# Routed experts on 128-row tiles of sorted tokens, in a fused attention and feed-forward kernel

## The diff under test

Each expert's weights are kept apart. Tokens are sorted by expert: for each expert `xs` in DRAM has a region of 1,024 rows, cleared at the start of the last attention by copies within DRAM. When attention ends, the two chosen experts of each token and its rank within each are found (batches 0 to 6 together, then batch 7), a table of 31 tiles of 128 rows (expert, first row) is made, and GpSimd scatters the normalised tokens to their rows by indirect DMA. Meanwhile the shared expert runs as 16 units (8 batches by 2 halves of 176 columns). Then come 31 tiles, whose expert and row are loaded from the table into registers; a tile's rows are loaded by SyncE, with seven loads issued before the first store, and its result is stored to `ye`. Last, GpSimd gathers two result rows per token and VectorE adds them with their weights.

```diff
+    HB = IE // 2
+    EXPERTS = 2 * PAIRS
+    MAXT = 2 * T // P + NE - 1
+    REGION = T
+    SHARED = 2 * NB
...
+        xs = nc.dram_tensor("xs", [NE * REGION + P, D], F32).ap()
+        zeros = nc.dram_tensor("zeros", [REGION, D], F32).ap()
+        ye = nc.dram_tensor("ye", [MAXT * P, D], F32).ap()
...
+            sp.wait_ge(sem["consts_ready"], 3)
+            sp.dma_start(zeros.rearrange("(p r) d -> p (r d)", p=P), w_lo[:, NCH - 2:NCH].rearrange("p c k n -> p (c k n)").bitcast(F32)).then_inc(sem["zero_copied"], 16)
...
+            def clear(e):
+                sp.dma_start(xs[e * REGION:(e + 1) * REGION].rearrange("(q r) d -> q (r d)", q=P),
+                             zeros.rearrange("(q r) d -> q (r d)", q=P)).then_inc(sem["zero_copied"], 16)
+
+            sp.wait_ge(sem["zero_copied"], 16)
+            for e in range(NE):
+                clear(e)
+            sp.dma_start(xs[NE * REGION:NE * REGION + P], zeros[0:P]).then_inc(sem["zero_copied"], 16)
...
+            sp.dma_start(x_all[:, 0:NB - 1], x_v[:, 0:NB - 1]).then_inc(sem["x_all_loaded"], 16)
+
+            def load_rows(i):
+                if i >= 4:
+                    sp.wait_ge(sem["rT_mm"], i - 3)
+                row = sp.value_load(tile_i[0:1, 1, i:i + 1], min_val=0, max_val=NE * REGION)
+                sp.dma_start(xt[:, i % 4], xs[bass.ds(row, P)]).then_inc(rows_loaded[i % 4], 16)
+
+            def store_rows(i):
+                sp.wait_ge(sem["y_done2"], NB + i + 1)
+                sp.dma_start(ye[i * P:(i + 1) * P], ys[:, i % 4]).then_inc(y_stored[i % 4], 16)
+
+            sp.wait_ge(sem["table_done"], 1)
+            sp.wait_ge(sem["zero_copied"], 16 * (NE + 2))
+            sp.wait_ge(sem["x_scattered"], 16 * 2 * NB)
+            for i in range(7):
+                load_rows(i)
+            for i in range(MAXT):
+                if i + 7 < MAXT:
+                    load_rows(i + 7)
+                store_rows(i)
...
+            def scatter(b, i):
+                pool.indirect_dma_start(xs[:], bass.IndirectOffsetOnAxis(ap=where_i[:, i, b:b + 1].bitcast(U32), axis=0), mn[:, b], None,
+                                        bounds_check=NE * REGION + P - 1).then_inc(sem["x_scattered"], 16)
+
+            def gather(b, i):
+                pool.indirect_dma_start(yg[:, b, i], None, ye[:], bass.IndirectOffsetOnAxis(ap=where_i[:, 2 + i, b:b + 1].bitcast(U32), axis=0),
+                                        bounds_check=MAXT * P - 1).then_inc(gathered[b // 2], 16)
...
+            load_up(2, 1)
+            routing_tables()
             divide(NB * UN - 1, 1)
-            load_down(0)
-            load_down(1)
-            for k in range(KB):
-                load_up(2, k)
-            load_down(2)
-            with pool.Fori(1, NB) as b:
-                expert_power(b)
+            power(ers[:, 0:NB - 1], evr[:, 0:NB - 1], NB - 1, sem["e_var"], 1, sem["e_rstd"])
+            for g in range(2):
+                for k in range(KB):
+                    load_up(g, k)
+            pool.wait_ge(sem["r_mm"], NB * UN)
+            for j in range(2):
+                load_down(j)
+            power(ers[:, NB - 1:NB], evr[:, NB - 1:NB], 1, sem["e_var"], 2, sem["e_rstd"])
+            pool.wait_ge(sem["zero_copied"], 16 * (NE + 2))
+            pool.wait_ge(sem["slots_done"], 1)
+            for b in range(NB - 1):
+                for i in range(2):
+                    scatter(b, i)
+            pool.wait_ge(sem["slots_done"], 2)
+            for i in range(2):
+                scatter(NB - 1, i)
+            pool.wait_ge(sem["places_done"], 1)
+            for q in range(4):
+                pool.wait_ge(y_stored[q], 16 * ((MAXT - 1 - q) // 4 + 1))
+            for b in range(NB):
+                for i in range(2):
+                    gather(b, i)
...
+            def rank_first():
+                n = NB - 1
+                pe.wait_ge(sem["consts_ready"], 5)
+                pe.wait_ge(sem["picked"], 1)
+                out_v = pN[:, 0:n * NE].rearrange("p (b e) -> p b e", b=n)
+                mm = pe.matmul(out_v, below[:], chosen[:, 0:n], start=True, stop=False)
+                for b in range(n - 1):
+                    mm = pe.matmul(out_v[:, b + 1:n], ones[:], chosen[:, b:b + 1].to_broadcast([P, n - 1 - b, NE]), start=False, stop=(b == n - 2))
+                mm.then_inc(sem["rank_mm"], 1)
...
+            def transpose_rows(i):
+                pe.wait_ge(rows_loaded[i % 4], 16 * (i // 4 + 1))
+                after(pe, sem["rT_lo"], i - 1)
+                for k in range(KB):
+                    mm = pe.transpose(pX[i % 2][:, k * P:(k + 1) * P], xt[:, i % 4, k * P:(k + 1) * P], ident[:])
+                mm.then_inc(sem["rT_mm"], 1)
...
+            def up(u, e):
+                i, b = u - SHARED, u // 2
+                if i < 0:
                     pe.wait_ge(sem["mT_lo"], b + 1)
-                    pe.wait_ge(sem["mT_hi"], b + 1)
-                after(pe, sem["silu_done"], n - 1)
-                after(pe, sem["h_done"], n - 1)
-                for ab, o, done in ((0, pa, sem["up_a"]), (1, pb2, sem["up_b"])):
-                    for i, (k, xs) in enumerate([(k, xs) for k in range(KB) for xs in (mTh, mTl)]):
-                        mm = pe.matmul(o[(p + par) % 2][:, 0:PW], xs[:, par, k], w13[:, k, ab, p], start=(i == 0), stop=(i == 2 * KB - 1))
-                    mm.then_inc(done, 1)
-
-            def transpose_h(n, q):
-                pe.wait_ge(sem["h_done"], n + 1)
-                after(pe, sem["hT_hi"], n - 1)
-                after(pe, sem["hT_lo"], n - 1)
-                for j in range(3):
-                    rows = min(P, PW - j * P)
-                    mm = pe.transpose(ph[q][0:rows, j * P:(j + 1) * P], hh[:, q, j * P:j * P + rows], ident[:])
+                    hi, lo = mTh[:, b], mTl[:, b]
+                else:
+                    pe.wait_ge(sem["rT_lo"], i + 1)
+                    hi, lo = xTh[:, i % 2], xTl[:, i % 2]
+                after(pe, sem["h_done"], u - 1)
+                if u == 0:
+                    pe.wait_ge(sem["g_exp"], 2)
+                if u == 1:
+                    pe.wait_ge(sem["slots_done"], 2)
+                    pe.wait_ge(sem["table_done"], 1)
+                for j, (k, w) in enumerate([(k, w) for k in range(KB) for w in (hi, lo)]):
+                    mm = pe.matmul(pU[u % 2][:, 0:2 * IE].rearrange("p (a i) -> p a i", a=2), w[:, k], w13[:, k, :, e],
+                                   start=(j == 0), stop=(j == 2 * KB - 1))
+                mm.then_inc(sem["up_mm"], 1)
...
+            def down(u, e):
+                shared = u < SHARED
+                v = u // 2 if shared else NB + u - SHARED
+                first, last = (not shared or u % 2 == 0), (not shared or u % 2 == 1)
+                if first:
+                    after(pe, sem["y_done2"], v - 1)
+                pe.wait_ge(sem["hT_lo"], u + 1)
+                for j, (r, h) in enumerate([(r, h) for r in range(2) for h in (hTh, hTl)]):
+                    mm = pe.matmul(pY[v % 2][:, 0:D], h[0:HB, u % 2, r], w2e[0:HB, r, e], start=(first and j == 0), stop=(last and j == 3))
...
+            pe.wait_ge(sem["qn_done"], NB * UN)
+            pe.wait_ge(sem["kn_done"], NB * UN)
+            pe.wait_ge(sem["v_saved"], NB * UN)
+            pe.wait_ge(sem["kT_saved"], NB * UN)
+            pe.wait_ge(sem["g_loaded"], 16)
+            for b in range(NB):
+                transpose_batch(b)
+                if b >= 1:
+                    gate(b - 1)
+            gate(NB - 1)
+            rank_first()
+            rank_last()
+            pe.wait_ge(sem["x3_done"], NB)
+            pe.wait_ge(up_loaded[2], 16 * KB)
+            pe.wait_ge(sem["mT_lo"], NB)
+            expert = [None] * 3
+            for u in range(SHARED + MAXT + 2):
+                if u == 2:
+                    pe.wait_ge(sem["down_loaded"], 32)
+                if SHARED - 1 <= u < SHARED - 1 + MAXT:
+                    transpose_rows(u - SHARED + 1)
+                if u == SHARED:
+                    for g in range(2):
+                        pe.wait_ge(up_loaded[g], 16 * KB)
+                if u < SHARED + MAXT:
+                    e = u % 3
+                    expert[e] = expert_of(u)
+                    if u >= SHARED:
+                        expert[e] = pe.value_load(tile_i[0:1, 0, u - SHARED:u - SHARED + 1], min_val=0, max_val=NE - 1)
+                    up(u, expert[e])
+                if 1 <= u < SHARED + MAXT + 1:
+                    transpose_h(u - 1)
+                if u >= 2:
+                    down(u - 2, expert[(u - 2) % 3])
...
+            for b in range(NB - 1):
+                save_batch(b)
+            gate_exp(slice(0, NB - 1), 0)
+            save_batch(NB - 1)
+            gate_exp(slice(NB - 1, NB), 1)
+            for u in range(SHARED + MAXT + 1):
+                if SHARED - 1 <= u < SHARED - 1 + MAXT:
+                    save_rows(u - SHARED + 1)
+                if u < SHARED + MAXT:
```

(190 more changed lines are left out.)

428 lines of the change are left out of this document (162 added, 266 removed).

## The program it belongs to

```python
T, E, I = 1024, 16, 176
scores = sigmoid(xf @ gate_w.T)              # xf: layernorm(x), T x 256
topv, topi = top_k(scores, 2)
topv = topv / topv.sum(axis=-1, keepdims=True)
dw = zeros((T, E)).at[arange(T)[:, None], topi].add(topv)
y = mlp(xf, sw1, sw2, sw3)                   # shared expert, hidden width 352
for e in range(E):                           # mlp: (silu(x @ w1.T) * (x @ w3.T)) @ w2.T
    y = y + mlp(xf, w1[e], w2[e], w3[e]) * dw[:, e:e + 1]
x = x + y
```

## The kernel as it stood

| | us |
|---|---|
| median of 3 runs (760.12 to 764.45) | 762.36 |
| the profiled execution | 764.41 |
| its span in the profile | 762.5 |
| TensorE busy (share of the span) | 654.0 (86%) |
| VectorE busy | 616.8 (81%) |
| ScalarE busy | 493.3 (65%) |
| GpSimd busy | 315.1 (41%) |

### Profiler output for the unedited kernel

The page is one execution under the profiler, slowest core; times in us unless marked ns, Lnnn a source line. Parts: engine busy times, 40 slices in busy tenths (PEclk is TensorE's granted clock), DMA queues, the critical chain, the costliest instruction groups (busy, mean ns, idle before and its releaser), DMA issues.

```text
span 762.5 us, 14723 instructions
## 1 busy us (share of the span) xinstructions
PE 654.0 (86%) x4208; PEld 581.2 (76%) x4208; DVE 616.8 (81%) x1548; ACT 493.3 (65%) x1959; POOL 315.1 (41%) x339
## 2 busy tenths in 40 slices
PE   3681605479999999999999999999987999999998
PEld 2361404368888888888888888888876999999997
DVE  4899898548988998989889889888887666667764
ACT  2535327267788778787878787888873555555553
POOL 1577455435645545546456455455455000000000
PEclk9786755679999999999999999999999999999999
DMA  9152033200000000000000000000019700000000
GB/s 286 32 194 83 28 109 112 76 7 2 8 15 9 8 21 0 7 21 7 7 14 7 14 7 7 21 0 8 15 37 357 183 9 8 7 7 7 7 8 8
DMA packets 25060, 33.54 MB, mean 44 GB/s; under 512 B 1872, under 2 KB 19904, under 8 KB 24768
## 3 DMA queue, kind: packets, MB, share of 16 engines
q1 hardware_dynamic: 20048, 23.37, 9.6%
q0 software_dynamic: 4976, 9.75, 5.5%
HBM read 25.10 MB, written 3.15 MB: 37 GB/s over the span
## 4 chain that ended last, share of the span: by engine, by line
PE 67%; DVE 22%; issue 5%; POOL 3%; DMA 1%; ACT 1%; SPq 1%; DVEq 0%; ACTq 0%
PE bank L742 12%; PE bank L683 7%; PE bank L762 7%; PE bank L672 7%; PE bank L624 6%; PE bank L636 6%; PE bank L657 6%; PE bank L650 5%; PE bank L640 3%; PE bank L751 3%; PE bank L664 3%; DVE ym L1288 2%; POOL small L327 2%; DVE yb L1280 1%; DVE small L1080 1%
## 5 line engine op out<-in xcount | busy, mean ns | idle before, releaser
L327 POOL TENSOR_TENSOR small<-small,nhalf 128x2 f32<-128x2 f32 (+3 forms) x159 | 129.0, 822 | 265.2 <-DVE small L1362 133.7
L436 POOL TENSOR_TENSOR prob<-prob,small 128x512 f32<-128x512 f32 x64 | 67.9, 1061 | 96.4 <-DVE small L1274 96.4
L954 ACT ACTIVATE prob<-bank,small 128x128 f32<-128x128 f32 x256 | 90.6, 371 | 8.5 <-DVE small L1269 8.1
L742 PE MATMUL bank<-w,mTh 128*128 128x352 f32 x288 | 93.0, 324 | 0.0
L742 PE MATMUL bank<-w,mTl 128*128 128x352 f32 x288 | 92.6, 323 | 0.0
L945 ACT ACTIVATE qkT<-bank,small 128x512 f32<-128x512 f32 x64 | 49.9, 780 | 46.5 <-PE bank L650 46.3
L1401 DVE SCALAR_TENSOR_TENSOR hh<-sil,dw,bank 128x176 f32<-128x176 f32 x144 | 50.7, 394 | 35.0 <-ACT sil L1008 29.9
L930 ACT ACTIVATE qn<-bank 128x128 f32<-128x128 f32 x256 | 67.2, 287 | 9.9 <-PE bank L624 9.9
L683 PE MATMUL bank<-wp_hi,zq 128*128 128x256 f32 x256 | 69.5, 305 | 3.8 <-DVE zq L1292 1.9
L650 PEld LDWEIGHTS bank<-ident,qn 128*128 128x128 f32 x384 | 41.8, 142 | 37.4 <-DVE qn L1260 32.1
L657 PE MATMUL bank<-qkT 128*128 128x128 f32 x512 | 67.6, 275 | 1.3 <-ACT qkT L947 1.3
(11 more groups left out here) (184 smaller groups left out, 1908.9 us busy)
## 6 DMA issues: line engine op xcount, KB each, us to landing
w<-w13T POOLq DMA_DIRECT2D x6, 1056.0 KB, 8.7
stage<-w_all SPq DMA_DIRECT2D x12, 512.0 KB, 3.9
stage<-wprojT SPq DMA_DIRECT2D x8, 512.0 KB, 3.4
w2s<-w2T POOLq DMA_DIRECT2D x6, 384.0 KB, 8.2
wkvx<-w_kvxT SPq DMA_DIRECT2D x1, 2048.0 KB, 8.7
x_tok<-x SPq DMA_DIRECT2D x1, 1024.0 KB, 5.8
ctx_all<-ctxT SPq DMA_DIRECT2D x1, 1024.0 KB, 8.0
out<-x_tok SPq DMA_DIRECT2D x2, 512.0 KB, 3.1
```

The lines of the kernel that those rows point to most:

```text
L327: pool.tensor_tensor(dst, src, nhalf[:, 0:n], ALU.pow).then_inc(done, 1)
L742: mm = pe.matmul(o[(p + par) % 2][:, 0:PW], xs[:, par, k], w13[:, k, ab, p], start=(i == 0), stop=(i == 2 * KB - 1))
L954: mm = copy(prob[:, h], pS[:, h * P:(h + 1) * P], ACT.Exp, bias=nmx[:, s % 2, h:h + 1], accum_out=rsum[:, s % 2, h:h + 1])
```

## Forecast, written ahead of the run

TensorE was taken to pace the expert stage, with added serial work at both ends: 588 + 25 + 94 + 30 = 737 us, plus 3 us for the zero copies, 740 us, between 716 and 772; 0.80 faster.

## On the chip

Change in run time: -4.1%.

The changed kernel takes 732.59 us (median of 4 runs, 727.89 to 733.56) against 763.4 us (4 runs, 760.12 to 765.28): a ratio of 0.959, 95% interval 0.954 to 0.964. The profiled execution is the shortest of them, 727.89 us, with a span (first instruction's start to last one's end) of 726.1 us.

The account below looks back on a forecast made before the run.

Parts of the forecast that it names:

- 588 us up to the stage: Start of the sum: the last projection's sum ends at 588 us, as in the kernel before.
- 1.6 us a shared unit and 2.2 a tile, 94 us in all: Expert stage: 16 shared units at 1.6 us and 31 routed tiles at 2.2 us, 26 + 68 = 94 us.
- an allowance for handovers between engines and a register load: Expert units: handovers and a register load, with VectorE's work, raise TensorE's 1.4 and 1.7 us to 1.6 and 2.2.
- 25 us before the first unit: Before unit 0: statistics, eight splits and some fifty dependent VectorE operations take 25 us with TensorE idle.
- the tail of 30 us: After the last tile: its store, 16 gathers at 1.3 us or more, combining and the last store, about 30 us.
- the scatters, which write the tokens to their sorted rows, hide behind the shared units: Before the tiles: 16 scatters, each over 0.75 us on GpSimd, are hidden by the shared units.
- 3 us for the zero copies: Early on: 17 MB of zeros copied within DRAM fit at 280 GB/s or more; 3 us added for a partial miss.
- the worst case of 785 us: Zero copies at half the rate: batch 1 waits over 50 us, kernel ends near 785 us; slower overall had chance 0.16.
- The forecast asked for 280: Zero copies: at 280 GB/s or more they fit between about 144 us and the next ctile load at 199 us.
- the wrong load: Early attention: the next batch's ctile load, leaving at 199 us, was taken as the load sharing the zero copies' queue.

## Afterwards

### Why the prediction was right, and which of its steps were off

**The main cause.** The stage does less on TensorE, which paces it, and pays part of that back in serial steps. Before, the stage's 72 units, about 2.45 us each, took 174.6 us from the end of the last projection's sum to the end of the span. Now the shared units take 21.4 us (without the up matmuls of the first two, which run earlier) and 31 tiles 57.0, together 78.4: 96 us less. Of these, 65 are given back: 27.8 for routing, 6.9 up to the arrival of the down weights, 30.3 for storing the last tile, gathering and combining. That leaves 31.2 us in the two traces; the medians differ by 30.8. That the number of units sets the end in the changed kernel is shown by the run with 23 tiles and not 31: it took 14.3 us less for the stage, 1.79 us a tile, with the routing and the tail unchanged to 0.1 us.

**The direction and the time.** Forecast were 740 us (716 to 772) and faster at 0.80; measured 732.6. The terms were off on both sides and partly cancelled: the sum was 588 us up to the stage, 25 before the first unit, 94 for the units, 30 behind them and 3 for the zero copies, and the trace of 726.1 us has 582.7, 34.7 (27.8 and 6.9), 78.4, 30.3 and nothing. That 740 comes within 8 us of the median is in part luck.

**Step that missed: 1.6 us a shared unit and 2.2 a tile, 94 us in all.** It measured 78.4. From the spacing of the matmuls the prediction itself had 1.4 and 1.7 us, and then added an allowance for handovers between engines and a register load. A tile took 1.71 us: TensorE was busy for 56.3 of 57.0 us, so three units in flight hid every handover, and the register load of an expert number took 0.30 us on TensorE's queue, off its path. The sum by the busiest engine was the right one. The spacing of the matmuls within a tile was 0.16 us as before, but 0.26 between the first two. The shared units would have been nearer 1.35 us each; the first ones ran at the half clock, with matmuls 0.29 and not 0.16 us apart, until about 623 us.

**Step that missed: 25 us before the first unit.** The routing chain itself took 27.8 us, near the estimate; TensorE was not idle in it but busy for 12.1 us, at half clock, and the first unit's up matmuls ran inside it, at 603.3 us. What was not in the sum is that TensorE then stood 4.9 us more for the down weights, the second load of which landed 33.8 us after its issue. Four runs take this apart. Loaded ahead of the up weights, that load still took 29.5 us, and the stage shrank by 5.0 us. Routing all batches in one pass brought the table 3.5 us sooner and the stage not at all (143.2 us against 143.4), since the weights ended last. With both edits the stage took 137.0 us. With each load to 88 partitions also cut into 80 and 8, the weights had landed 20.9 us after the first issue and not 29.4, TensorE did not wait for them, and the stage took 134.3 us.

One way out was not tried. The shared units need no table, yet the code lets TensorE start the second of them only when the table is done (it stood 5.7 us for it), and VectorE does its part of them only behind the routing. What it would bring to run them meanwhile is not shown.

The Trainium skill, in "DMA: Bandwidth & Descriptors", section "Why a DMA increments its semaphore by 16 and not by 1", says that a DMA runs on the largest number of engines up to 16 that divides the slowest dimension of both sides. By it 88 partitions would use 11 engines, with 8 partitions each, and the cut pair at most 6 each; as an estimate from that page the time would fall to about 6/8. The measured fall, from 29.4 to 20.9 us for both loads together, is close to that; which engines ran the loads, no view read here shows. The same section names an exception, a spread over all 16 with 6 partitions each, by which, as an estimate, the cut would have brought nothing; the measured fall speaks against it here. The trace of the kernel before has the same bytes in the same 1 KB pieces, to 128 and 96 partitions, landed within 22.4 us with other loads among them, so the pieces alone are not the reason.

**Right: the tail of 30 us.** From the end of the last tile's matmuls to the end it took 30.3. Sixteen gathers start 1.33 us apart on GpSimd (1.3 was the guess), 20 us in a row, after a store and before a landing of 3 us, the combining and the last store.

**Right: the scatters, which write the tokens to their sorted rows, hide behind the shared units.** They started 1.3 us apart from 600.9 to 620.3 us, and the first tile's rows were transposed at 638.8.

**Not needed: 3 us for the zero copies, and the worst case of 785 us.** The seventeen copies within DRAM that clear the sorted rows, 16.9 MB, were issued from 139.7 us, and the last landed 45.5 us after its issue at 150.1, thus at 195.6: 302 GB/s. The forecast asked for 280, but its own times, from 144 us to the next batch's ctile load at 199.4, ask for 305; the copies were in time since they started 4 us earlier. The forecast also watched the wrong load. The ctile load was issued at 195.0 us and landed in at most 3.3 us, but the next batch's x_norm load, on the same queue, was issued at 165.1 us, behind the copies and while they ran, and took 30.8 us and not 2.1. It landed at 195.9, just behind the last copy, and VectorE read it first at 204.3. So 8 us were left, by luck: three regions more, at 3.5 us each by the same rate (an estimate), would have made the attention wait.

**On two choices in the change.** Issuing the tile loads more than four ahead of the stores is needed: with four ahead and not seven, a load waits in SyncE's queue behind the store of a result, a tile took 3.22 us and not 1.71, and the kernel 775.3 us in its one run, slower than before the change. Routing batches 0 to 6 apart from the last brings nothing: in one pass the stage took 143.2 us and not 143.4.

### What to carry to other kernels

Where work is sorted to be cut down, price the units by the busiest engine alone if several are in flight, and then list what is serial at both ends: here two thirds of the 96 us saved went there, to a chain of small dependent operations, to late weights and to gathers that one engine issues one by one. On an in-order queue, count how many slots ahead of a result's store a load must be issued so that store issue, load issue and landing fit. And look at the partition count of a load: here two loads to 88 partitions, which the kernel waited for, landed sooner when each was cut into 80 and 8.

### What the runs showed of the hardware that was not expected

- Two loads of together 3.2 MB in 1 KB pieces to 88 partitions, with no load ahead of them, landed 29.4 to 30.9 us after the first issue, and 20.9 us when cut at partition 80; up weights behind them ran at over 400 GB/s.
- Copies of 16.9 MB within DRAM ran at 302 GB/s beside the attention without delaying it, but a small load that was issued behind them on the same queue took 30.8 us and not 2.1.
- A load of one table entry into a register took 0.27 us on SyncE's queue and 0.30 on TensorE's. With register-addressed weights the first two matmuls of a tile started 0.26 us apart and the rest 0.16, as before.
- An indirect DMA of 128 rows of 1 KB holds GpSimd for 0.97 us (scatter) or 1.01 us (gather), with 0.3 us between two; one plain load of the kernel before holds it for 0.75 us.
